# Eight of ACT's sixteen subtractions per tile go to POOL in a Mamba-2 layer kernel

## The diff under test

ACT's subtraction for batch 0, eight instructions of 128x128 elements a tile, is done by POOL as a subtraction and a minimum with zero, at the beginning of POOL's cycle. As it has the other sign, the exponential of batch 0 has scale 1.0 instead of -1.0. ACT keeps the eight of batch 1. The semaphores that the subtractions raise are the same.

```diff
                 @block.scalar
                 def _(act):
-                    def drop(t, b):
-
-                        u = t * 2 + b
-                        act.wait_ge(rows_loaded[b], (t + 1) * 16)
+                    def drop(t):
+
+                        u = t * 2 + 1
+                        act.wait_ge(rows_loaded[1], (t + 1) * 16)
                         after(act, "y_full", u - 2)
-                        for c, h in per_chunk_head(b):
-                            act.activation(em[:, b, h, c], rows[:, b, h, bass.ts(c, CH)], ACT.Relu, scale=-1.0,
-                                           bias=cs_at(t, b, c, h)).then_inc(s[DROPS[b]], 1)
+                        for c, h in per_chunk_head(1):
+                            act.activation(em[:, 1, h, c], rows[:, 1, h, bass.ts(c, CH)], ACT.Relu, scale=-1.0,
+                                           bias=cs_at(t, 1, c, h)).then_inc(s["drops1"], 1)
 
                     def exps(t, b):
 
                         act.wait_ge(s[DROPS[b]], 2 * NC * (t + 1))
-                        act.activation(em[:, b], em[:, b], ACT.Exp, scale=-1.0).then_inc(s["exp_done"], 1)
+                        act.activation(em[:, b], em[:, b], ACT.Exp, scale=(1.0, -1.0)[b]).then_inc(s["exp_done"], 1)
...
                     for n in range(1, TILES + 1):
-                        for b in range(BATCH):
-                            drop(n - 1, b)
+                        drop(n - 1)
                         if n < TILES:
                             tap_next(n, 0)
...
+                    def drop(t):
+
+                        u = t * 2
+                        pool.wait_ge(rows_loaded[0], (t + 1) * 16)
+                        after(pool, "y_full", u - 2)
+                        for c, h in per_chunk_head(0):
+                            pool.tensor_scalar(em[:, 0, h, c], rows[:, 0, h, bass.ts(c, CH)], cs_at(t, 0, c, h), 0.0,
+                                               ALU.subtract, ALU.min).then_inc(s["drops0"], 1)
+
                     for n in range(1, TILES + 1):
+                        drop(n - 1)
                         for b in range(BATCH):
                             decay(n - 1, b)
```

## The computation

```python
A_cs = jnp.cumsum(A_dt, axis=-1)
Lmat = jnp.exp(segsum(A_dt))
Gm = jnp.einsum('bclhn,bcshn->bclsh', Cc, Bc)
M = Gm * Lmat.transpose(0, 2, 3, 4, 1)
Y_diag = jnp.einsum('bclsh,bcshp->bclhp', M, X)
...
Y_off = jnp.einsum('bclhn,bchpn->bclhp', Cc, prev_states) * sdo[..., None]
y = (Y_diag + Y_off).reshape(b, L, H, P) + D_res
xg = scan_out * jax.nn.silu(gate)
```

## Baseline

| | before |
|---|---|
| median of three runs | 1683.79 us |
| profiled execution | 1681.99 us |
| its span | 1680.3 us |
| mean granted TensorE clock | 0.993 |
| busy: PE, DVE, ACT, POOL | 1605.2, 1240.1, 1172.2, 699.1 us |
| one tile of the scan near the middle (start of POOL's w_lo, 802.42 to 819.57) | 17.15 us |

### Profiler output for the unedited kernel

How to read it: one execution, slowest core, us unless ns; L and a number is a source line. 1 busy time by engine, 2 the same in 40 slices (tenths; PEclk the granted TensorE clock), 3 DMA queues, 4 the chain that set the end, 5 groups by cost and what they waited for, 6 DMA issues and landing times. The chain is left out here.

```text
span 1680.3 us, 28479 instructions
## 1 busy us (share of the span) xinstructions
PE 1605.2 (96%) x10404; PEld 1345.6 (80%) x10404; DVE 1240.1 (74%) x2065; ACT 1172.2 (70%) x2321; POOL 699.1 (42%) x486
## 2 busy tenths in 40 slices
PE   5899999999999999999999999999998899999999
PEld 4678878888888888888888888888887688888887
DVE  5888767676766767676766767676766898888896
ACT  3454487888878787888888787878888454444442
POOL 3312255655656565656656565656555000000000
PEclk9999999999999999999999999999999999999999
DMA  3031155454544545454545545454646744333421
GB/s 135 1 113 38 48 170 199 139 197 148 183 162 167 179 151 195 143 200 141 190 155 174 172 157 189 146 199 138 195 151 201 262 151 151 128 117 131 151 101 51
DMA packets 125754, 252.89 MB, mean 151 GB/s; under 512 B 8752, under 2 KB 44720, under 8 KB 123440
## 3 DMA queue, kind: packets, MB, share of 16 engines
q1 hardware_dynamic: 125616, 251.07, 44.1%
HBM read 212.24 MB, written 38.80 MB: 149 GB/s over the span
## 5 line engine op out<-in xcount | busy, mean ns | idle before, releaser
L509 DVE SCALAR_TENSOR_TENSOR hs<-bank,par,hs 128x511 f32<-128x511 f32 (+2 forms) x384 | 286.7, 747 | 330.5 <-ACT hs L501 321.4
L58 PE MATMUL bank<-x_hi,w_hi 128*128 128x512 f32 x1152 | 460.5, 400 | 1.3 <-DVE bc L509 1.3
L60 PE MATMUL bank<-x_hi,w_lo 128*128 128x512 f32 x1152 | 449.4, 390 | 0.0
L59 PE MATMUL bank<-x_lo,w_hi 128*128 128x512 f32 x1152 | 448.9, 390 | 0.0
L840 ACT ACTIVATE em<-rows,cs_tok 128x128 f32<-128x128 f32 x1024 | 306.0, 387 | 2.9 <-DMA rows<-cs_rows 2.9
L155 POOL TENSOR_TENSOR w_lo<-w_raw,w_hi 128x1024 fp32r<-128x1024 f32 x72 | 173.0, 2403 | 210.9 <-ACT w_hi L151 210.9
L60 PEld LDWEIGHTS bank<-x_hi,w_lo 128*128 128x128 f32 x1152 | 216.3, 188 | 45.8
L58 PEld LDWEIGHTS bank<-x_hi,w_hi 128*128 128x128 f32 x1152 | 216.7, 188 | 42.4 <-issue 2.1
L59 PEld LDWEIGHTS bank<-x_lo,w_hi 128*128 128x128 f32 x1152 | 216.8, 188 | 40.4
L980 POOL TENSOR_TENSOR xw<-xd,to_end 128x384 f32<-128x384 f32 x128 | 104.0, 833 | 348.4 <-DVE xd L907 348.4
L989 POOL TENSOR_TENSOR cg<-grow,c_ch 128x768 f32<-128x768 f32 x128 | 233.8, 1848 | 3.2 <-DMA grow<-cs_grow 3.2
(11 more groups left out here) (160 smaller groups left out, 2728.3 us busy)
## 6 DMA issues: line engine op xcount, KB each, us to landing
rows<-cs_rows SPq DMA_DIRECT2D x128, 512.0 KB, 5.1
grow<-cs_grow SPq DMA_DIRECT2D x128, 384.0 KB, 6.6
w_raw<-w_pairs SPq DMA_DIRECT2D x72, 512.0 KB, 3.9
gated<-yg SPq DMA_DIRECT2D x128, 256.0 KB, 6.0
g_raw<-gated SPq DMA_DIRECT2D x15, 2048.0 KB, 8.0
cb<-w_out SPq DMA_DIRECT2D x16, 1024.0 KB, 7.1
xt<-x SPq DMA_DIRECT2D x4, 512.0 KB, 5.2
x_plus_ffn<-cb SPq DMA_DIRECT2D x8, 256.0 KB, 2.1
```

The lines of the kernel that those rows point to most:

```text
L58: pe.matmul(out, a_hi, b_hi, start=first, stop=False)
L59: pe.matmul(out, a_hi, b_lo, start=False, stop=False)
L60: return pe.matmul(out, a_lo, b_hi, start=False, stop=last)
L509: dve.scalar_tensor_tensor(dst[:, back:], bank[:, 0:SEQ - back], now[:, TAPS - 1 - back:TAPS - back], dst[:, back:], ALU.mult, ALU.add).th ...
```

## On the chip

New time over old: 1.0946, so slower.

The kernel after takes 1842.71 us (median of four, 1841.98 to 1843.33), beside 1683.62 us for the kernel before in the same measurement: a ratio of 1.0946, 95% interval 1.0927 to 1.0965. It is 159 us slower. A tile of the scan takes 19.61 us instead of 17.15, and 63 times that difference, 2.46 us, is 155 us. The granted clock hardly changed (0.990 of full speed, before 0.993).

A forecast was written before the change was run, and what follows sets the result against it. A loop of ACT and DVE, as long as the 17.15 us tile, was taken to bound it, with TensorE nearly full. A gain of 0.5 us a tile over 63 tiles, 32 us, gave 1652 us (1641 to 1672).

The forecast's parts named there:

- a loop of ACT and DVE: In a scan tile, silu to second convolution, as long as the tile (17.15 us); the change takes 2.4 us out.
- POOL's price: Start of POOL's cycle: eight subtractions take 2 to 3.5 us, within its 5.30 us idle before the decay multiplications.
- The wait of the mix: DVE's first mix, starting near 815.6 within POOL's two cg products, loses 0.4 to 2.2 us.
- the worse case: Even with the larger loss of DVE's first mix, the tile's loop is 0.2 to 0.4 us shorter.
- The strongest way to a slower kernel: Subtractions of 0.8 us start POOL's chain 2.5 us late, mixes queue, tile grows 0.5 us: 1715 us; slower: 0.10.

## Review

### Why the prediction was wrong

It said 1652 us (1641 to 1672), faster with a chance of 0.83; measured were 1842.7 us, against 1683.6 before.

In a tile of the scan DVE makes, for each batch, the mix: the product of the exponentials and the masked CB, both in SBUF, which TensorE needs for its outputs. POOL makes in a fixed order, after the eight subtractions that the change gives it, xw (from DVE's xd), the gating products, the two cg products and w_lo, the low half of the next weights, for which it needs ACT's w_hi.

The main cause of the loss: the mix of batch 0 stands behind POOL's two cg products and w_lo, 7.00 us for an instruction of 1.22, and TensorE, and POOL's next subtractions behind it, wait for that. With its second operand read from PSUM, and nothing else changed, the kernel took 1691.1 us instead of 1842.7, though POOL's subtractions were as slow as ever. Before the change the mix of batch 0 ran in a pause of POOL (start and length in us, and idle time before):

```profile
817.92 1.22 DVE L916 TENSOR_TENSOR em<-em,cb 128x1024 f32<-128x1024 f32 x1
...
818.43 1.06 ACT L151 ACTIVATE w_hi<-w_raw 128x1024 fp32r<-128x1024 f32 x1
...
819.57 2.41 POOL L155 TENSOR_TENSOR w_lo<-w_raw,w_hi 128x1024 fp32r<-128x1024 f32 x1 [1.73 <-ACT w_hi L151]
```

The steps of the prediction, one by one:

- **That a loop of ACT and DVE bounds a tile, and that ACT's subtractions are in it: right.** ACT's subtractions went from 4.78 to 2.44 us, DVE's idle time before its convolution from 5.05 to 2.72 us. With POOL's eight subtractions made one instruction the mix of batch 0 took 1.5 to 2.5 us, and the kernel 1662.1 us, 21 us less than before the change, where 32 were forecast.
- **POOL's price, "2 to 3.5 us, an estimate, so they end before xd is there and delay nothing": wrong.** Eight take 5.56 us, 0.716 us each. The estimate took the price per column from w_lo, POOL's difference of two tensors (1024 columns in 2.40 us, 2.3 ns each), and held one tensor input for no dearer. A subtraction and a minimum with scalars took 3.70 us for 1024 columns in one instruction; beside the eight of 0.716 us this comes to about 3.3 ns a column and 0.29 us an instruction (an estimate from the two). Taking constants in place of the scalar from SBUF saved only 0.08 us of 0.72. So xw starts 1.4 us after xd is ready. By itself that is the smaller part: the same eight made by POOL in the kernel before, with ACT unchanged, cost 44 us, and in the kernel whose mix of batch 0 reads PSUM they are as slow, and the kernel takes only 7.7 us more than the one before the change.
- **The wait of the mix, "lose 0.4 to 2.2 us", and "even in the worse case the loop is 0.2 to 0.4 us shorter": the step that failed.** It measured 5.78 us (7.00 less 1.22). The conflict itself had been read rightly from a mix of 2.21 us that stood behind w_lo, but the price counts the cg products alone. What was missed is that w_lo would follow cg without a gap. Before the change POOL waited 1.73 us for ACT's w_hi at that point, and the mix of batch 0 ran in that pause, in 1.22 us. The change makes ACT, and so w_hi, earlier, and makes POOL later, and so closes the pause from both sides. By these rows the relief alone would close it (an estimate): w_hi, done at 819.49, would be done 2.4 us earlier, at 817.1, before the cg products end at 817.83. In the kernel after, the mix then loses cg and w_lo together. The kernel with the subtractions on POOL and ACT both shows this from the other side: w_hi is late there, POOL pauses 0.42 us, the mix takes 2.31 us, and the kernel 1727.6 us.
- **The strongest way to a slower kernel, 1715 us, from subtractions of 0.8 us each:** right in its parts (0.716 us; the mixes queue behind POOL), and too small, 0.5 us a tile where 2.46 were measured. No term of it is as large as the 5.78 us that the mix of batch 0 lost.
- **What a blocked mix does to the order of limits** was not seen: once its end is set by POOL, POOL's whole chain is in the loop, and DVE's work just ahead of the mix is out of it. With a DVE instruction of 1.22 us put ahead of the mix the kernel took 1841.7 us, no more than without.

The Trainium skill, in "SBUF — State Buffer", section "SBUF: two separate sides", says that DVE and GpSimd (POOL) share a pair of ports, that a DVE instruction with two inputs in SBUF contends for it with a GpSimd instruction that reads SBUF, and that whoever starts first has it for the whole instruction while the other fully blocks. The traces agree as to one instruction (2.21 us behind w_lo, 1.21 us with the operand in PSUM), and go further: a mix that has begun to wait was passed over by at least two more POOL instructions in all 62 tiles of the kernel after that have a w_lo.

Open stays why a waiting mix is let in between two POOL instructions in some kernels and passed over in others. Between the two cg products it was let in in 63 of 64 tiles with the one wide subtraction (batch 0), in 63 of 64 with cg made to wait for the mix of batch 0 (there the mix of batch 1), in about half with constants for both scalars, and in none with the eight subtractions of the change. The moment at which it starts does not decide it: 1.22 us into the first cg product it was let in in one kernel and passed over in another, and in the kernel with constants 20 of 35 mixes that started 0.74 to 0.81 us into it were let in and 15 passed over. Where POOL paused, it was let in each time. So the runs show what the long mix costs, and not why it occurs in every tile of the kernel after.

### What to carry to other kernels

Before work is moved to POOL, look for DVE instructions with two SBUF operands on the critical path, and list the pauses of POOL in which they run now: a pause that comes from waiting for the relieved engine vanishes with the relief. As the worst case, count a blocked instruction as waiting for POOL's whole unbroken run, not for one instruction of it. And take the price of a POOL instruction from a row of the same form; a form with one tensor input was dearer per column here than one with two.

### What the runs showed of the hardware

- POOL's subtraction and minimum with scalars, 128x128 in fp32: 0.716 us; with both scalars constant 0.638 us; 128x1024 in one instruction 3.70 us. Its difference of two tensors: 2.40 us for 128x1024; its product of two tensors of 128x768: 1.84 us. ACT's instruction for the same 128x128: 0.387 us.
- A DVE product of two SBUF operands can stand behind three POOL instructions in a row (7.00 us, of which 1.22 are its own), the last two of which began after it had. The same product with one operand in PSUM took 1.21 us beside POOL's gating and cg products. DVE's convolutions, whose other input is PSUM, took 0.75 us each in all kernels, beside busy POOL or not.
- Where the mix was let in between the two cg products, the second took about 1 us longer (2.8 instead of 1.8 us, the pair 4.62 instead of 3.65): the blocking goes both ways.
